# A Macaron transformer block on one core: a new table of merge weights for two streams, one value bank for two head groups, one query projection instead of two, and a fourth scores bank for the first ticks

## The chip, the cores and the metric

One core of a Trainium2 chip runs the whole program. The metric is the device time of one execution in microseconds; lower is better.

## The reference

The input is 16 sequences of 512 tokens by 128 features, in fp32. Each sequence goes through six residual steps, each behind a layer norm:

The rotary step needs, for each query, the projection and the same projection with the two halves of a head swapped.

## The kernel before

**Stages.** The body is written as stages, each a Python generator that every engine walks: `ffn` (14 ticks), `attn0` (10), `pre` (6: norm, query, key and value products, rotary, and a split of queries and keys into three bf16 parts), `heads` (66: the 16 small heads), `moe` (20: output product, norm, gate, 12 units of a w1 and a w3 product, each with its w2 products two ticks later) and `linear` (7). A tick is what stands between two `yield`s. The first three ticks of all but `heads` are a front: statistics on VectorE, a root on GpSimd, the normalised tile on VectorE, four transposes on TensorE, a copy on ScalarE. In `moe` the front is ticks 2 to 4 and unit k is tick 6 + k.

**Two streams.** Sequences are worked in two streams, 0 and 1 (called A and B here), half a round apart. In each of 8 turns A does ffn, attn0, ffn, pre, heads, moe, linear, pre, heads, moe, and B does heads, moe, linear, pre, heads, moe and then ffn, attn0, ffn, pre of its next sequence. Turns 1 to 6 are a hardware loop. Before turn 0, B's first four stages run alone; in the last turn B has only its first six.

**The merge.** `weave` (L396 to L408) makes one order of the two streams' ticks: each tick has a weight, from `FFN_W`, `ATTN0_W`, `PRE_W`, `HEADS_W`, `MOE_W`, `LINEAR_W`, and the next tick is that of the stream whose sum of weights would be the lower. Every engine walks the same order, and each engine's queue is strictly in order, so a tick that waits on an engine holds what stands behind it there, of either stream.

**PSUM.** Each stream owns four of the eight banks. In `heads` three are a ring (`RING_BANKS`), and the fourth, `AV`, takes the value products.

**heads.** For each group g of 4 query heads that share a key head, ticks 11g to 11g + 10 are the 11 `mx_unit`s: TensorE writes masked scores into a ring bank (L710, L712), VectorE takes the row maxima (L1277), which frees it. GpSimd splits the maxima into three bf16 parts (L979 to L982), TensorE transposes them (L736), ScalarE copies and issues a DMA that puts them as rows into `Qs`. Ticks 11g + 18 to 11g + 27 are the 10 `t_unit`s: transposed scores (L747) into a ring bank, exp on ScalarE (L898), a causal select on GpSimd (L995). Then `av_quad` multiplies by the values (L759) into `AV`; after a group's third, ScalarE copies `AV` to `OT` (L905), four transposes (`tr4`, L516) turn it back into `AV`, and `normalize` divides on VectorE (L1284, L1285). The next group's first `av_quad` waits for that (L754). The first tick of `heads` (weight 19.5) waits until the DMAs that stack `Qs` and `Ks` have landed: SP issues one of them after the first projection (L484), the others after each part.

**pre.** TensorE computes the swapped queries with weights of their own (`w_qs`, L692) into one bank and the queries (`w_q`, L693) into another. VectorE multiplies the first by the sine (L1241), the second by the cosine (L1242), adds them (L1244), does the same for the keys, and takes the parts' rests (L1255, L1259), with copies on ScalarE between; L1262 copies the values to `Vp`.

## Time and profile before

| | |
|---|---|
| median of 3 runs | 4248.83 us (4243.27 to 4253.24) |
| the profiled execution | 4246.25 us, of it 4244.5 us span |
| PE busy | 3563.4 us, 84% |
| DVE busy | 2597.1 us, 61% |
| ACT busy | 1732.7 us, 41% |
| POOL busy | 1205.5 us, 28% |
| mean granted TensorE clock | 0.951 of 2.4 GHz |

Busy time is the time in which at least one instruction of the engine runs. A TensorE instruction's end is modelled and includes the pipeline, so a busy TensorE is not one at its peak. An fp32 product of 512 columns has two records. The clock is granted at one of two levels, 1.2 or 2.4 GHz; the column gives the mean of a stretch as a share of 2.4. Turn 3, on which the rows below dwell, runs from 1680.7 to 2203.3 us. What stands in it, by the order of the instructions:

| us | stream A | stream B |
|---|---|---|
| to 1703.0 | ffn 0 to 5 | its stacking DMAs are on their way |
| 1703.0 to 1788.9 | ffn, attn0, ffn | heads |
| 1788.9 to 1806.7 | pre | moe 0 to 5 |
| 1806.7 to 1826.8 | DMAs on their way | moe 6 to 11 alone |
| 1826.8 to 1875.6 | heads 0 to 37 | moe 12 to 19, linear |
| 1875.6 to 1894.8 | heads 38 to 49 | pre |
| 1894.8 to 1908.8 | heads 51 to 63 alone | DMAs on their way |
| 1908.8 to 1924.9 | heads 65, moe 0 to 5 | heads 0 to 18 |
| 1924.9 to 1945.5 | moe 6 to 8 | heads 19 to 24 |
| 1945.5 to 2007.6 | moe 9 to 19, linear | heads 25 to 65, moe 0 and 1 |
| 2007.6 to 2021.7 | pre | moe 2 to 5 |
| 2021.7 to 2041.6 | DMAs on their way | moe 6 to 11 alone |
| 2041.6 to 2203.3 | heads, moe | moe 12 to 19, ffn, attn0, ffn, pre |

### The profile page before, as it was taken

To read this page: it belongs to the slowest core of one execution; us is meant where nothing else is said; L and a number is where in the kernel's file an instruction comes from. 1 tells how busy PE (TensorE), PEld (TensorE's weight loads), DVE (VectorE), ACT (ScalarE), POOL (GpSimd) and SP (SyncE) were. 2 spreads that over 40 slices of the span, in tenths; PEclk is the share of its full clock that TensorE was granted. 3 is DMA by queue.
4 is the path that set the end of the run, shared out by engine and by line. 5 is a ranking of instruction groups with operands and counts; after the bars stand their busy time and mean duration, and the time that the engine had idled before them with its cause. 6 is when DMAs were issued, how large, how long until landed. Compare 5 with 4: busy or idle time off the path is not lost.

```text
span 4244.5 us, 74868 instructions
## 1 busy us (share of the span) xinstructions
PE 3563.4 (84%) x22373; PEld 2144.2 (51%) x22692; DVE 2597.1 (61%) x7345; ACT 1732.7 (41%) x3123; POOL 1205.5 (28%) x2308
## 2 busy tenths in 40 slices
PE   5888898888888888888888888888888888888788
PEld 3544555445554455544555445544455544555454
DVE  5664656646566565665656656666566665666654
ACT  1434444343344443444434444244442444434444
POOL 0133321332223332233312333123331233222333
PEclk9998999989999999999999999999999999999999
DMA  1000000100001000010010100101001000000000
GB/s 53 18 16 18 18 3 19 21 14 18 9 14 23 12 18 18 6 32 2 19 21 5 30 3 17 21 11 24 8 12 21 16 19 16 4 18 16 16 16 6
DMA packets 54563, 68.94 MB, mean 16 GB/s; under 512 B 6728, under 2 KB 52176, under 8 KB 52496
## 3 DMA queue, kind: packets, MB, share of 16 engines
q1 hardware_dynamic: 52208, 62.17, 7.4%
q8 instruction: 199, 3.26, 0.3%
q14 instruction: 236, 1.93, 0.2%
q10 hardware_dynamic: 1920, 1.57, 0.1%
HBM read 9.20 MB, written 4.19 MB: 3 GB/s over the span
## 4 chain that ended last, share of the span: by engine, by line
PE 60%; DVE 20%; issue 7%; ACT 5%; DMA 3%; POOL 3%; SPq 1%; ACTq 1%; DVEq 0%; POOLq 0%
PE bank L665 7%; PE bank L671 6%; PE bank L759 6%; PE bank L682 6%; PE bank L554 5%; PE bank L563 5%; DVE nmax L1277 4%; PE bank L747 4%; PE bank L710 4%; PE bank L516 3%; PE bank L712 2%; DVE stats L1044 2%; DVE X L1228 1%; POOL roots L931 1%; ACT work L898 1%
## 5 line engine op out<-in xcount | busy, mean ns | idle before, releaser
L1277 DVE TENSOR_REDUCE nmax<-bank 128x1 f32<-128x512 f32 (+3 forms) x1408 | 852.1, 638 | 334.0 <-PE bank L712 321.4
L898 ACT ACTIVATE work<-bank 128x512 f32<-128x512 f32 x1280 | 736.9, 596 | 654.9 <-PE bank L747 467.2
L995 POOL TENSOR_SCALAR_AFFINE_SELECT work<-work 128x256 f32<-128x256 f32 (+1 forms) x1280 | 465.4, 367 | 1099.8 <-ACT work L898 1085.9
L959 POOL TENSOR_TENSOR work<-work 128x512 f32<-128x512 f32 x384 | 487.2, 1269 | 961.6 <-DVE work L1211 483.4
L747 PE MATMUL bank<-Qs,Ks 128*128 128x512 bf16 x1919 | 433.7, 302 | 138.3 <-DVE nmax L1277 103.4
L710 PE MATMUL bank<-Ks,Qs 128*128 128x384 bf16 (+3 forms) x1929 | 488.7, 303 | 69.6 <-DVE nmax L1277 61.2
L1211 DVE SCALAR_TENSOR_TENSOR work<-work,bank 128x512 f32<-128x512 f32 x384 | 263.8, 687 | 462.5 <-PE bank L671 442.1
L665 PE MATMUL bank<-xT,w 128*128 128x512 f32 x768 | 424.9, 636 | 83.9 <-ACT work L860 82.5
L682 PEld LDWEIGHTS bank<-w,work 128*128 128x128 f32 x3072 | 400.7, 192 | 161.9 <-issue 153.4
L712 PE MATMUL bank<-causalb,identb 128*128 128x128 bf16 x2048 | 397.3, 223 | 38.2 <-DMA Qs<-Qs 27.9
L857 ACT ACTIVATE work<-bank 128x512 f32<-128x512 f32 x384 | 228.5, 595 | 462.1 <-PE bank L665 462.1
L682 PE MATMUL bank<-w,work 128*128 128x128 f32 x3072 | 407.0, 275 | 0.9 <-POOL work L959 0.5
L671 PE MATMUL bank<-xT,w 128*128 128x512 f32 x768 | 399.3, 602 | 3.0 <-DVE work L1211 3.0
L759 PE MATMUL bank<-work,Vp 128*32 128x512 f32 (+3 forms) x4096 | 370.8, 458 | 30.5 <-POOL work L995 25.0
L931 POOL TENSOR_TENSOR roots<-sums,minus_half 128x4 f32<-128x4 f32 (+1 forms) x128 | 152.1, 1188 | 703.9 <-DVE sums L1052 280.7
L747 PEld LDWEIGHTS bank<-Qs,Ks 128*128 128x128 bf16 x2048 | 163.5, 99 | 365.8 <-DVE nmax L1277 187.8
L563 PEld LDWEIGHTS bank<-W,work 128*128 128x128 f32 x2048 | 270.6, 194 | 115.9 <-issue 97.1
L1127 DVE SCALAR_TENSOR_TENSOR X<-bank,wroute,X 128x128 f32<-128x128 f32 x960 | 267.9, 343 | 66.2 <-PE bank L563 65.8
L710 PEld LDWEIGHTS bank<-Ks,Qs 128*128 128x128 bf16 x2048 | 204.4, 100 | 202.6 <-DVE nmax L1277 73.6
L807 ACT ACTIVATE work<-bank,b 128x512 f32<-128x512 f32 x256 | 176.0, 687 | 276.0 <-PE bank L554 274.6
L554 PE MATMUL bank<-xT,W 128*128 128x512 f32 x512 | 282.7, 639 | 0.0
L563 PE MATMUL bank<-W,work 128*128 128x128 f32 x2048 | 275.7, 278 | 1.6 <-DVE X L1127 1.6
(155 smaller groups left out, 4425.7 us busy)
## 6 DMA issues: line engine op xcount, KB each, us to landing
Qs<-Qs SPq DMA_DIRECT2D x64, 384.0 KB
Qs<-q_part SPq DMA_DIRECT2D x96, 128.0 KB
Ks<-k_part SPq DMA_DIRECT2D x288, 32.0 KB
Xin<-in_x SPq DMA_DIRECT2D x16, 256.0 KB, 6.0
out_x<-X SPq DMA_DIRECT2D x16, 256.0 KB, 2.3
w<-in_w SPq DMA_DIRECT2D x3, 768.0 KB
Qs<-nmaxT ACTq DMA_DIRECT2D x128, 12.0 KB
Qs<-Qs SPq DMA_DIRECT2D x32, 48.0 KB
```

The costliest lines, as they stand in the source:

```text
L554: mm(bank[:, S0[s] + e % 2, :], W1[:, e, :], x, start=True, stop=True).then_inc(z_ready[s].sem, 1)
L563: i = mm(bank[:, (Y1, Y0)[d % 2][s], t * P:(t + 1) * P], hT[s][:, d % 2, t * P:(t + 1) * P], W2[:, d, :], start=True, stop=True)
L665: mm(bank[:, S0[s], :], w13[:, 0, e, c * P:(c + 1) * P], x, start=True, stop=True)\
L671: mm(bank[:, S1[s], :], w13[:, 1, e, c * P:(c + 1) * P], x, start=True, stop=True)\
L682: i = mm(bank[:, (Y1, Y0)[e % 2][s], t * P:(t + 1) * P], gT[s][:, u % GR, t * P:(t + 1) * P], w2[:, e, c, :], start=(c == 0 and t == 0), s ...
L710: mm(bank[:, b, c * w:(c + 1) * w], Qs[s][:, g * REP + j, t * P:w], Ks[s][:, g, 0:w], start=True, stop=True)
L712: i = mm(bank[:, b, c * w + t * P:(c + 1) * w], identb[:, :], causalb[:, :], start=False, stop=True, skip_group_check=True)
L747: i = mm(bank[:, b, col:col + (T - q0) * P], Ks[s][:, g, kt * P:(kt + 1) * P], Qs[s][:, g * REP + j, q0 * P:], start=True, stop=True)
L759: i = mm(bank[32 * j:32 * j + 32, AV[s], q0 * P:], Vp[s][:, kt, g, :], E[s][:, (g * TU + u) % RING, col:col + (T - q0) * P], start=(kt == ...
L898: A(E[s][:, m % RING, :], bank[:, ring_bank(("t", (g, u)), s), :], ACT.Exp, scale=float(HD) ** -0.5).then_inc(e_ready[s].sem, 1)
L959: G.tensor_tensor(gT[s][:, u % GR, :], upT[s][:, u % 2, :], h1T[s][:, u % 2, :], ALU.mult)\
L1277: V_.tensor_reduce(nmax[s][:, g % 2, heads[0]:heads[0] + c, t], src, AX_X, ALU.max, negate=True).then_inc(mx_used[s].sem, 1)
```

## The change

**Merge weights.** The six tables get other numbers (`FRONT_W`, a part of five of them, too), and in `weave` the second stream starts 12 units ahead. The sum over a stream's turn was 514.6 and is 472.0; `HEADS_W` stays.

**One bank for two groups.** Groups 2p and 2p + 1 write their value products into different columns of one `AV` bank, with the denominators in columns 16 and 17 of each 32 (`DEN`). The copy to `OT`, the four transposes, and the reciprocal come once for a pair; the division is two instructions on a pair; the copy into `Vp` is two instructions of half the size.

**One query projection.** The product with `w_qs` is gone. VectorE makes the sine product in two instructions of 64 partitions, each reading the other half of the one projection.

**A lent bank.** Ring uses in ticks 0 to 21 of `heads` may take the `AV` bank as a fourth one.

**What moves: place 1, TensorE at the turn's end.** Before, from B's last query products (key product, then the value product L698) to B's first scores (L710). L682 and the like are the MoE's w2 products, L441 is the loop's branch, L529 are products that only keep the engine at work, L516 transposes, L548 the gate, L554 and L563 the experts:

order
L694 MATMUL bank<-xT_1,mproj 64x512
L682 MATMUL bank<-w2,work_0 128x128 x4
L698 MATMUL bank<-mproj,xT_1 128x32 x4
L682 MATMUL bank<-w2,work_0 128x128 x4
L441 UNCONDITIONAL_BRANCH
L529 MATMUL bank<-zeros,identb 128x512 x6
...
L516 MATMUL bank<-ident,XN_0 128x128 x4
L548 MATMUL bank<-Wg,xT_0 128x8 x4
L554 MATMUL bank<-xT_0,W1 128x512 x2
...
L563 MATMUL bank<-W2,work_0 128x128 x4
L554 MATMUL bank<-xT_0,W1 128x512
...
L710 MATMUL bank<-Ks_1,Qs_1 128x512


Now (here L678, L684, L695 are the MoE's products, L722 and L724 the scores, L542 the keep-warm products, L529 the transposes):

order
L710 MATMUL bank<-mproj,xT_1 128x32 x4
L678 MATMUL bank<-xT_0,w13 128x512
L684 MATMUL bank<-xT_0,w13 128x512
L695 MATMUL bank<-w2,work_0 128x128 x4
...
L695 MATMUL bank<-w2,work_0 128x128 x12
L454 UNCONDITIONAL_BRANCH
L542 MATMUL bank<-zeros,identb 128x512 x4
...
L722 MATMUL bank<-Ks_1,Qs_1 128x512
L724 MATMUL bank<-causalb,identb 128x128
...
L542 MATMUL bank<-zeros,identb 128x512 x2
...
L529 MATMUL bank<-ident,XN_0 128x128 x4
L722 MATMUL bank<-Ks_1,Qs_1 128x512


Before, one tick of A's MoE and six of its ffn stood between B's value product and B's scores. Now it is five ticks of the MoE (ticks 15 to 19) and two of the ffn, and B's first three score ticks stand ahead of the ffn's transposes.

**Place 2, TensorE from A's first `pre` to its `heads`.** Before (L665, L671, L682 are B's MoE unit):

order
L698 MATMUL bank<-mproj,xT_0 128x32 x4
L665 MATMUL bank<-xT_1,w13 128x512
L671 MATMUL bank<-xT_1,w13 128x512
...
L665 MATMUL bank<-xT_1,w13 128x512
...
L682 MATMUL bank<-w2,work_1 128x128 x4
...
L710 MATMUL bank<-Ks_0,Qs_0 128x512
L712 MATMUL bank<-causalb,identb 128x128
...
L665 MATMUL bank<-xT_1,w13 128x512
L671 MATMUL bank<-xT_1,w13 128x512
L682 MATMUL bank<-w2,work_1 128x128 x4
L710 MATMUL bank<-Ks_0,Qs_0 128x512


Now:

order
L705 MATMUL bank<-xT_0,mproj 128x512
L706 MATMUL bank<-xT_0,mproj 64x512
...
L678 MATMUL bank<-xT_1,w13 128x512
L684 MATMUL bank<-xT_1,w13 128x512
L695 MATMUL bank<-w2,work_1 128x128 x4
L710 MATMUL bank<-mproj,xT_0 128x32 x4
...
L678 MATMUL bank<-xT_1,w13 128x512
L684 MATMUL bank<-xT_1,w13 128x512
L695 MATMUL bank<-w2,work_1 128x128 x4
...
L695 MATMUL bank<-w2,work_1 128x128 x8
...
L722 MATMUL bank<-Ks_0,Qs_0 128x512
...
L695 MATMUL bank<-w2,work_1 128x128 x4


The units of B's MoE that stand alone between A's value product and A's scores were 0 to 5 (ticks 6 to 11). They are now 5 upward (ticks 11 to 18), and units 0 to 4 stand beside A's `pre`. The same holds at A's second `pre`.

**Place 3, TensorE where B's second `heads` begins**, with the streams' numbers at the names (A is _0, B is _1). Before:

order
L747 MATMUL bank<-Qs_0,Ks_0 128x128
L747 MATMUL bank<-Qs_0,Ks_0 128x384
...
L759 MATMUL bank<-work_0,Vp_0 32x384 x4
L759 MATMUL bank<-work_0,Vp_0 32x128 x4
L710 MATMUL bank<-Ks_1,Qs_1 128x512
L712 MATMUL bank<-causalb,identb 128x128
L516 MATMUL bank<-ident,work_0 128x128 x4
L710 MATMUL bank<-Ks_1,Qs_1 128x512
L712 MATMUL bank<-causalb,identb 128x128
...
L516 MATMUL bank<-ident,heads_out_0 128x128 x4


Now:

order
L722 MATMUL bank<-Ks_0,Qs_0 128x384
L724 MATMUL bank<-causalb,identb 128x128
L722 MATMUL bank<-Ks_1,Qs_1 128x512
L724 MATMUL bank<-causalb,identb 128x128
...
L722 MATMUL bank<-Ks_0,Qs_0 128x384
L724 MATMUL bank<-causalb,identb 128x128
...
L762 MATMUL bank<-Qs_0,Ks_0 128x512
L722 MATMUL bank<-Ks_1,Qs_1 128x512
L724 MATMUL bank<-causalb,identb 128x128
...
L722 MATMUL bank<-Ks_0,Qs_0 128x256
...
L762 MATMUL bank<-Qs_0,Ks_0 128x512
L776 MATMUL bank<-work_0,Vp_0 32x384 x4


Before, A's `heads` was at its last transposes (L516) when B's began. Now it is at tick 40, and from there to its end each tick of it has one of B's beside it; ticks 25 to 39 of A stand alone ahead of that, while B's DMAs are on their way. The MoE that follows in A has B's ticks 26 to 65 beside it, where it had 3 to 56.

Across a turn, the fronts of A's and B's `linear` and of B's `ffn` now stand beside ticks 3 to 9 of the other stream's `heads` (B's `linear` and `ffn`) or beside the first ticks of a MoE (A's `linear`). Before, they stood beside ticks 23 to 30 or 54 to 60 of `heads`.

## Rows read from the trace of the kernel before

**Rows 1.** The page: busy time, and the chain that ended last.
```profile
PE 3563.4 (84%) x22373; PEld 2144.2 (51%) x22692; DVE 2597.1 (61%) x7345; ACT 1732.7 (41%) x3123; POOL 1205.5 (28%) x2308
...
PE 60%; DVE 20%; issue 7%; ACT 5%; DMA 3%; POOL 3%; SPq 1%; ACTq 1%; DVEq 0%; POOLq 0%
```

**Rows 2.** Turn 3 by stretch: length, busy PE, PEld, DVE, ACT, POOL, clock.
```profile
1677.90:1703.00 25.10, 13.35 (x50) 8.56 (x51) 11.60 (x43) 4.40 (x8) 1.01 (x1) 0.59 0.41 83
...
1788.90:1806.70 17.80, 14.61 (x66) 8.35 (x65) 11.80 (x48) 2.89 (x5) 2.73 (x2) 0.81 0.02 4
1806.70:1826.80 20.10, 14.83 (x58) 7.96 (x58) 14.19 (x34) 8.33 (x16) 6.34 (x5) 1.00 0.41 73
...
1875.60:1894.80 19.20, 14.92 (x106) 7.56 (x104) 13.39 (x36) 9.40 (x18) 5.92 (x15) 0.94 0.06 16
1894.80:1908.80 14.00, 9.08 (x70) 3.45 (x70) 1.31 (x4) 7.22 (x14) 4.51 (x12) 0.84 0.57 103
1908.80:1924.90 16.10, 12.53 (x87) 8.21 (x90) 13.78 (x35) 1.78 (x3) 1.91 (x5) 0.89 0.02 6
1924.90:1945.50 20.60, 14.08 (x64) 7.11 (x64) 11.21 (x25) 8.12 (x15) 5.65 (x13) 0.83 0.01 2
...
2007.60:2021.70 14.10, 10.38 (x43) 5.01 (x43) 9.29 (x37) 1.82 (x3) 2.65 (x2) 0.88 0.02 5
2021.70:2041.60 19.90, 14.63 (x57) 7.91 (x57) 13.74 (x33) 8.33 (x16) 6.33 (x5) 1.00 0.40 75
...
sum 522.20, PE 441.59 PEld 266.65 DVE 322.36 ACT 216.38 POOL 150.77; mean PE 19.20 PEld 11.59 DVE 14.02 ACT 9.41 POOL 6.56
```

**Rows 3.** The chain of waits over the turn's end.
```profile
1674.37 0.87 PE bank L693 x2
1675.27 0.69 DVE work L1241
...
1682.08 0.27 DVE Vp L1262
...
1683.56 4.93 issue
...
1692.51 1.13 PE bank L516 x4
```

**Rows 4.** Timeline at one set of transposes.
```profile
1909.06 0.42 PEld L516 LDWEIGHTS bank<-ident,work 128*128 128x128 f32 x4
...
1909.45 0.10 PEld L710 LDWEIGHTS bank<-Ks,Qs 128*128 128x128 bf16 x1
```

**Rows 5.** Groups by line: transposes, their copy, a rotary product.
```profile
L516 PE MATMUL bank<-ident,work 128*128 128x128 f32 x512 | 82.5, 286 | 10.3 <-ACT work L905 10.3
...
L905 ACT ACTIVATE work<-bank 128x512 f32<-128x512 f32 x128 | 76.4, 597 | 83.1 <-PE bank L759 82.5
...
L516 PEld LDWEIGHTS bank<-ident,work 128*128 128x128 f32 x512 | 58.4, 147 | 20.1 <-ACT work L905 18.9 <-issue 0.6
...
L1247 DVE TENSOR_TENSOR work<-bank,cossink 32x512 f32<-32x512 f32 x32 | 21.7, 679 | 0.4
```

**Rows 6.** Waits: TensorE for a bank of the ring.
```profile
PEld bank L747 <- DVE nmax L1277: 187.8, 231, 3.8
```

**Rows 7.** Timeline: VectorE beside GpSimd, and TensorE's wait.
```profile
1927.87 1.27 POOL L959 TENSOR_TENSOR work<-work 128x512 f32<-128x512 f32 x1 [1.53 <-DVE work L1211]
1928.04 1.12 DVE L1092 TENSOR_TENSOR tie<-tie,rank 128x16 f32<-128x16 f32 x1
...
1930.86 0.31 PE L710 MATMUL bank<-Ks,Qs 128*128 128x128 bf16 x1 [2.99 <-DVE nmax L1277]
```

**Rows 8.** Busy time by stretch, three places.
```profile
1821.56:1826.77 5.21, 5.21 (x26) 3.30 (x25) 1.36 (x3) 2.17 (x4) 2.53 (x2) 1.00 0.39 79
...
111.30:131.70 20.40, 11.47 (x49) 7.38 (x48) 11.74 (x40) 5.15 (x8) 1.01 (x1) 0.75 0.43 82
4149.00:4191.10 42.10, 33.72 (x288) 14.63 (x292) 17.01 (x33) 25.07 (x45) 16.18 (x50) 0.96 0.03 9
```

More of the change, by code:

```diff
@@ L128, in macaron_kernel @@
     AV_AT = {av_tick(g, v): (g, v) for g in range(KV) for v in range(QUADS)}
-    OTURN_AT = {oturn_tick(g): g for g in range(KV)}
-    RING_USES = []
+    OTURN_AT = {oturn_tick(2 * p + 1): p for p in range(PAIRS)}
+    USES = []
     for k in range(HEADS):
-        RING_USES += [("mx", MX_AT[k])] if k in MX_AT else []
-        RING_USES += [("nmax", NMAX_AT[k])] if k in NMAX_AT else []
-        RING_USES += [("t", T_AT[k])] if k in T_AT else []
+        USES += [(k, ("mx", MX_AT[k]))] if k in MX_AT else []
+        USES += [(k, ("nmax", NMAX_AT[k]))] if k in NMAX_AT else []
+        USES += [(k, ("t", T_AT[k]))] if k in T_AT else []
+    LENT = RING_BANKS
+    LENT_UNTIL = av_tick(0, 0) - 2
+    oldest, last_in, RING_BANK, RING_PREVIOUS = list(range(RING_BANKS + 1)), {}, {}, {}
+    for k, use in USES:
+        if k >= LENT_UNTIL and LENT in oldest:
+            oldest.remove(LENT)
+        b = oldest.pop(0)
+        oldest.append(b)
+        RING_BANK[use], RING_PREVIOUS[use] = b, last_in.get(b)
+        last_in[b] = use
     def ring_bank(use, s):
-        return RING0[s] + RING_USES.index(use) % RING_BANKS
+        return RING0[s] + RING_BANK[use]
     T_UNITS = [("first", j) for j in range(REP)] + [("third", 0), ("third", 2)] + [("rest", j) for j in range(REP)]
@@ L399, in weave @@
             ahead = [[(w, program) for weights, program in stream for w in weights] for stream in streams]
-            walked = [0.0 for _ in ahead]
+            walked = [0.0, -12.0][:len(ahead)]
             while any(ahead):
@@ L691, in pre @@
                 pe.wait_ge(xT_ready[s].sem, xT_ready[s].at(f, 1))
-                mm(bank[:, S1[s], :], w_qs, x, start=True, stop=True).then_inc(proj_ready[s].sem, 1)
                 mm(bank[:, S0[s], :], w_q, x, start=True, stop=True).then_inc(proj_ready[s].sem, 1)
@@ L760, in av_quad @@
                                E[s][:, (g * TU + u) % RING, col:col + (T - q0) * P],
-                               start=(kt == 0), stop=True, skip_group_check=True)
+                               start=(kt == 0 and g % 2 == 0), stop=True, skip_group_check=True)
                     i.then_inc(av_done[s].sem, 1)
@@ L1030, in _ @@
             for stream in range(2):
-                V_.memset(Vp[stream][:, :, :, HD:HD + 1], 1.0)
+                for b in range(2):
+                    V_.memset(Vp[stream][:, :, b::2, DEN + b:DEN + b + 1], 1.0)
             dve.wait_ge(loaded.sem, 16 * len(loads))
@@ L1238, in pre @@
                 yield from front(f, s, X[s], True, True)
-                dve.wait_ge(proj_ready[s].sem, proj_ready[s].at(n, 2))
-                V_.tensor_tensor(rope_b[s][:, :], bank[:, S1[s], :], sinq[:, :], ALU.mult)
+                dve.wait_ge(proj_ready[s].sem, proj_ready[s].at(n, 1))
+                for here, there in halves:
+                    V_.tensor_tensor(rope_b[s][here, :], bank[there, S0[s], :], sinq[there, :], ALU.mult)
                 V_.tensor_tensor(rope_a[s][:, :], bank[:, S0[s], :], cosq[:, :], ALU.mult).then_inc(rope_mul[s].sem, 1)
```

104 lines of the change are left out of this document (55 added, 49 removed).

## Prediction

> **What bounds the kernel now.** I read the page first. TensorE is busy for 84% of the span and holds 60% of the chain that ended last; VectorE holds 20% of it at 61% busy [rows 1]. So TensorE's queue sets the time, in part by its own work and in part by what it waits for. Then I cut turn 3 into 23 stretches at the places where a stage of one stream begins or ends [rows 2]. Their sum row gives 441.6 us busy of 522.2, so TensorE is idle for 80.6 us of a turn. The idle time isn't spread evenly. It sits where a norm's front, a `pre`, or a MoE's first units have little of the other stream beside them, and the clock falls there too (0.59 in the first stretch, 0.81, 0.84, 0.83, 0.88 in others). Where both streams have steady work there is none: two MoE units alone fill 5.21 us of 5.21 [rows 8]. The question for a new merge is therefore which waits it puts beside which work.
>
> **The removed work.** I cost it against the profiled execution, 4246.25 us (2.6 us under the median shown).
>
> The swapped projection takes 0.87 us of TensorE [rows 3] in each of 32 `pre`s: 27.8 us. The four transposes of a group hold its weight path for 0.39 us, from 1909.06 to the next load at 1909.45 [rows 4]; half of 128 such sets go: 25.0 us. Together 52.8 us. Of a turn TensorE is busy for 441.6 of 522.2 us [rows 2], and where it waits, less work before the wait gives nothing, so I take 85% of it: **-45 us** (bounds 0 and -52.8).
>
> Ahead of those transposes TensorE's two rows waited 10.3 and 18.9 us for the copy to `OT` [rows 5]. The two may overlap; half goes with half the copies: -5 to -15, I take **-10**. ScalarE loses 64 copies of 597 ns [rows 5] and VectorE 64 reciprocals. ScalarE is at 41% [rows 1], so its 38 us is hidden.
>
> VectorE gets one instruction more in each `pre`. The sine product is now two of 64 partitions; a key product on 32 partitions takes 679 ns [rows 5], as long as the 0.69 us of the one on 128 [rows 3], so each half costs the whole. In the query chain that is +0.69 against -0.87 for the projection that isn't waited for: nothing. Where VectorE's queue is the bound it would be up to +22 us; at 61% busy [rows 1] I take none of it.
>
> The lent bank and the missing wait at a pair's second group act on waits for the ring and for `AV`. The ring wait is large, 187.8 us on one row alone [rows 6], but it ends when VectorE gets to its maxima. Another bank lends slack and makes no maximum faster, and it is there for 22 of 66 ticks only. Bounds 0 and -63 (a third of that row); I take **-10**, near the lower end: such a wait, 2.99 us in [rows 7], lasts until VectorE is done with something else.
>
> **The merge**, by the turn, from [rows 2]:
>
> 1. *The turn's end*, 1677.9 to 1703.0: 25.1 us, 13.35 busy, clock 0.59. The wait runs through a stall of 4.93 us with no releaser as the loop goes round, then statistics, root and norm, to the transposes at 1692.51 [rows 3]. That chain stays. After it, 10.5 us of ffn run with the clock mostly low and nothing of B beside them; now B's scores stand in between. B's DMAs may be the last to land there, but five MoE ticks ahead of the norm cover them. Bounds 0 and -10.3 (the clock's share, 0.41 of 25.1); I take -5.
> 2. *Two of A's `pre`s beside B's MoE*, 1788.9 to 1826.8 and 2007.6 to 2041.6: idle 3.2 + 5.3 and 3.7 + 5.3, clock 0.19 of 17.8 and 0.12 of 14.1, in all 22.6 us. Today both fronts wait together and then the MoE's first units wait alone. Now the MoE's front stands beside the ffn's experts, its units 0 to 4 fill A's front, and the units left alone are of the kind that filled 5.21 of 5.21 us [rows 8]. What stays is VectorE's rotary chain, 7.1 us from 1675.27 to the end of 1682.08 [rows 3], ahead of the MoE's next product. Bounds 0 and -22.6; I take -10.
> 3. *B's second `pre`, the wait for its DMAs, and the start of its `heads`*, 1875.6 to 1945.5: idle 4.3, 4.9, 3.6 and 6.5, clock 0.06 of 19.2, 0.16 of 14.0, 0.11 of 16.1 and 0.17 of 20.6, in all 28.0 us. Today A's `heads` ends alone and B's first scores meet the front and the routing of A's MoE. Now A's ticks 25 to 39, with scores and exps in each, cover the DMAs, and two `heads` share the queue after. Bounds 0 and -28.0; I take -11.
> 4. *What is late next*: three fronts (B's `linear` and `ffn`, A's `linear`) move to where the other stream has ticks of some 0.3 us each. The nearest row where fronts meet is 2007.6 to 2021.7, idle 3.7 of 14.1. Bounds 0 and +3 x 8.9 (the wait of item 1 from the stall at 1683.56 to 1692.51); I take +4 each, +12.
> 5. *GpSimd against VectorE*: a comparison of 16 columns on VectorE took 1.12 us, and ended with the 1.27 us multiply of GpSimd that had begun 0.17 us ahead of it; TensorE's bank wait was 2.99 us [rows 7]. A's rotary adds and rests, six with both inputs in SBUF, now stand beside MoE units that each have such a multiply. Bounds 0 and +4 x 6 x 1.1 = +26; I take +3, since each can meet one only where it has just begun.
>
> The Trainium skill (SBUF — State Buffer, Who interferes with whom) has the pair of ports that the two engines share as an exclusive lock: whoever starts first keeps it for the whole instruction, and a VectorE instruction with two SBUF inputs takes part. By that rule the trace's 1.12 us is such a wait, and it speaks against this change: every rotary instruction that meets a multiply would stand to its end, toward the +26 of item 5 and not the 3.
>
> Sum of the five: -11 us a turn. Seven turns are whole, and the last has half of the places: 7.5 x -11 = **-83 us**.
>
> *The two ends.* Before turn 0 B's DMAs have only two ticks of A's ffn in front of them and not six; in 111.3 to 131.7 TensorE was busy for 11.47 us [rows 8], of which I give back 6. In the last turn A's `heads` runs alone from tick 3 and not 23. Ticks 23 to 65 alone took 42.1 us, about 1 us a tick [rows 8]; 20 more, most of them scores alone, would take some 14, for 7 less in MoE ticks beside them. Together **+13 us** (bounds 0 and +27).
>
> Sum: -45 - 10 - 10 - 83 + 13 = -135, from 4246.25 to 4111, or 4114 on the median's scale. I forecast **4110 us**, 3.3% faster.
>
> **The rivals.**
>
> *The merge is worth nothing*, only the work goes. For it: idle time that is moved may come back at once, as two in-order queues share one limit. Then the time is 4246 - 65 + 13 = 4194, some **4195 us**. Chance 0.16.
>
> *The merge is worth much more*: 28.0 and 22.6 us go almost whole, and the fronts cost little, for -30 a turn. For it: TensorE had 80.6 us of idle time. Against it: the rotary chain and the loop's stall are still there. 4246 - 65 - 225 + 13 = 3969, **3970 us**. Chance 0.16.
>
> *VectorE's chains stop both streams.* Place: ticks 23 to 39 of A behind B's rotary chain, and MoE units 4 to 9 behind A's. Before, ticks 44 to 54 of `heads`, which need no maximum, stood behind B's chain; now each tick there needs one from the queue in which 7.1 us of rotary work stands [rows 3], and the ring has three banks. If the whole 7.1 us is waited for in all four `pre`s of a turn and the gains of items 1 to 3 are gone, the merge costs about +20 a turn: 4246 - 65 + 150 + 13 = 4344, **4345 us**. The point from which it decides: the work and the ends give -52, so the merge must cost over 7 us a turn. Against it: B's first `pre` stood beside MoE units already and that stretch was well filled. Chance 0.12.
>
> *A part does nothing*: the lent bank may never be waited on. That is within the forecast (10 us).
>
> **How the numbers follow.** The forecast has 0.56, with a range of its own of 4050 to 4165. The range of 3985 to 4225 holds it, the rival at 4195, and the upper half of the one at 3970, and leaves out the slower one. A difference under 0.2%, 8 us, can't be told from none here. Faster: 0.56 + 0.16 + 0.16 less 0.03 for what falls near the old time, 0.85; same 0.03; slower 0.12.
>
> **What would show it.** In the new profile: 32 pairs of query-projection records where there were 64 and 256 transposes of `OT` where there were 512; a turn of some 504 us; TensorE's idle time in a turn down from 80.6 to near 70; MoE units alone ahead of A's `heads` with 2.6 us each and no wait; the transposes of B's `linear` and `ffn` waiting longer than before. The forecast is wrong if the rows of VectorE's maxima hold more of TensorE's waits in ticks 23 to 39 than the stretch 1875.6 to 1908.8 lost, if B's first score tick waits for its DMAs by several us at the turn's start, or if the turn isn't shorter by 10 us.

## The result, and the profile after

The changed kernel takes **3963.48 us** (median of four runs, 3962.5 to 3968.11) where the kernel before took 4247.25 beside it. The ratio is 0.9332, with a 95% interval of 0.9318 to 0.9347: 6.7% faster, 284 us. The forecast was 4110 us with a range of 3985 to 4225, so the sign was right and the time lies below the range, 22 us under its lower bound and near the rival "the merge is worth much more" (3970 us).

The parts of the change that the runs below take apart, cut to their core (`...` stands for lines left out; giving each group its own copy again also takes its transposes, waits, reciprocal and division):

```diff
-    FRONT_W = [3.5, 4.5, 3]
+    FRONT_W = [3.5, 3.82, 3]
-    MOE_W = [4, 3] + FRONT_W + [3] + [3.5] * (NU + 2)
+    MOE_W = [3.67, 2.87] + FRONT_W + [2.77] + [2.41] * (NU + 2)
...
-    PRE_W = FRONT_W + [2.5, 3, 3]
+    PRE_W = FRONT_W + [2.85, 1.46, 1.01]
...
-            walked = [0.0 for _ in ahead]
+            walked = [0.0, -12.0][:len(ahead)]
...
-                mm(bank[:, S1[s], :], w_qs, x, start=True, stop=True).then_inc(proj_ready[s].sem, 1)
...
-                    if k in AV_AT and AV_AT[k][1] == QUADS - 1:
+                    if k in AV_AT and AV_AT[k][1] == QUADS - 1 and AV_AT[k][0] % 2:
...
-                V_.tensor_tensor(rope_b[s][:, :], bank[:, S1[s], :], sinq[:, :], ALU.mult)
+                for here, there in halves:
+                    V_.tensor_tensor(rope_b[s][here, :], bank[there, S0[s], :], sinq[there, :], ALU.mult)
```

The page after has these lines on the engines and on the chain of waits [rows 1]. The profiled execution took 3968.11 us, its span was 3966.4:

```profile
span 3966.4 us, 74013 instructions
...
PE 3473.6 (88%) x22079; PEld 2066.8 (52%) x22372; DVE 2633.4 (66%) x7347; ACT 1690.6 (43%) x3059; POOL 1202.3 (30%) x2308
...
PE 66%; DVE 18%; issue 6%; ACT 4%; POOL 3%; DMA 1%; ACTq 1%; SPq 1%; DVEq 0%; POOLq 0%
```

TensorE's share of the span is 88% where it was 84%, and of the chain 66% where it was 60%. The mean granted clock is 0.966 where it was 0.951. With two levels, 1.2 and 2.4 GHz, that is 2 x 0.034 x 3966.4 = 270 us at the lower one, where it was 2 x 0.049 x 4244.5 = 416.

Turn 3 now runs from 1584.4 to 2068.9, cut where a stage of either stream begins [rows 2]. Columns are the stretch, its length, busy time and count of each engine, the granted clock, and the DMAs:

```profile
1584.40:1620.70 36.30, 32.55 (x219) 20.98 (x224) 30.08 (x92) 12.81 (x21) 5.41 (x17) 0.96 0.05 15
...
1680.60:1722.40 41.80, 36.53 (x160) 21.32 (x161) 29.09 (x76) 15.98 (x30) 16.35 (x13) 1.00 0.18 37
1722.40:1738.70 16.30, 12.88 (x84) 8.81 (x85) 12.80 (x34) 1.75 (x5) 2.84 (x6) 0.90 0.00 1
1738.70:1773.10 34.40, 25.31 (x178) 10.69 (x179) 26.25 (x57) 15.53 (x27) 10.29 (x28) 0.95 0.28 55
...
1922.10:2004.30 82.20, 73.20 (x535) 44.66 (x543) 55.87 (x172) 39.05 (x70) 20.41 (x59) 0.96 0.02 5
...
2028.70:2068.90 40.20, 32.89 (x148) 20.41 (x147) 26.48 (x69) 13.81 (x26) 14.55 (x11) 0.96 0.20 40
sum 484.50, PE 429.15 PEld 257.01 DVE 327.32 ACT 210.96 POOL 150.31; mean PE 33.01 PEld 19.77 DVE 25.18 ACT 16.23 POOL 11.56
```

The turn is 484.5 us long and was 522.2. TensorE is idle for 55.4 us of it, where it was 80.6 (both traces lack over 1% of their matmul records: they have 22373 where the weight loads are 22692, and 22079 where these are 22372, so both idle times are somewhat too high). A's first `pre` lies in the stretch from 1680.6 to 1722.4, with the clock at 1.00; its first half before had 0.81 [rows 2]. The first stretch is the turn's start, where 25.1 us had 13.35 of work before. The stretches with the clock under 1.00 are the turn's two ends and the places where B's `linear` and `pre`, or its `ffn` and `attn0`, stand beside A's `heads`.

Over the turn's end, some instructions of VectorE and then some of TensorE, each with its start, its length, and the idle time ahead of it [rows 3]:

```profile
2048.32 0.68 DVE L1267 TENSOR_TENSOR work<-work 32x512 f32<-32x512 f32 x1
...
2066.57 1.13 DVE L1244 SCALAR_TENSOR_TENSOR X<-bank,wroute,X 128x128 f32<-128x128 f32 x4 [1.77 <-PE bank L695]
2071.11 0.87 DVE L1060 BATCH_NORM_STATS2 stats<-Xin 128x6 f32<-128x128 f32 x4 [3.42 <-issue]
...
2073.86 1.11 DVE L1084 TENSOR_SCALAR XN<-Xin,mv,roots 128x128 f32<-128x128 f32 x4 [1.19 <-POOL roots L946]
...
2065.29 1.16 PE L695 MATMUL bank<-w,work 128*128 128x128 f32 x8 [0.47 <-POOL work L974]
2069.33 1.49 PE L542 MATMUL bank<-zeros,identb 128*128 128x512 bf16 x3 [2.88 <-DMA Qs<-Qs]
2070.61 0.63 PE L722 MATMUL bank<-Ks,Qs 128*128 128x512 bf16 x1
...
2075.03 0.66 PE L529 MATMUL bank<-ident,XN 128*128 128x128 f32 x4 [2.21 <-DVE XN L1084]
```

B's rotary products and sums on VectorE (L1258 to L1267) are done 18 us ahead of A's last update of `X`, and the whole chain, to the copy into `Vp`, is done at 2058.0, 8.6 us ahead of it. The stall as the loop goes round is still there, 3.42 us where it was 4.93, and so are the statistics and the norm. But TensorE has B's scores from 2070.61 on, and waits 2.88 and 2.21 us where one wait held it from the last MoE unit to 1692.51 before [rows 3].

TensorE's waits for a norm, first before, then after. Columns are the sum, how often, and the longest:

```profile
PE bank L516 <- DVE XN L1068: 80.9, 25, 9.4
...
PE bank L516 <- DVE XR L1068: 49.9, 17, 4.2
...
PE bank L516 <- DVE XR L1071: 15.5, 16, 2.4
```

```profile
PE bank L529 <- DVE XN L1084: 31.7, 27, 3.9
...
PE bank L529 <- DVE XR L1084: 23.3, 25, 4.2
...
PE bank L529 <- DVE XR L1087: 2.1, 1, 2.1
```

Together 146.3 us before and 57.1 after. Most of that is the turn's end and A's `pre`s, not the fronts that item 4 of the prediction moved. In turn 3, TensorE's transposes for B's `linear` and B's `ffn` waited for nothing before (1862.61 and 2077.48) and wait 0.55 us each now (1731.03 and 1928.49). Those for A's `linear` waited 0.71 us (2000.65) and wait 0.90 (1872.55).

### The profile page after: what moved, and what is told of

It is laid out like the page before. It is cut to its first block, busy times and chain, and to the rows that moved or that the text cites. A ratio compares the mean times of both kernels' runs of the same rounds, so it can differ in the third digit from the quotient of the medians.

```text
span 3966.4 us, 74013 instructions
## 1 busy us (share of the span) xinstructions
PE 3473.6 (88%) x22079; PEld 2066.8 (52%) x22372; DVE 2633.4 (66%) x7347; ACT 1690.6 (43%) x3059; POOL 1202.3 (30%) x2308
## 4 chain that ended last, share of the span: by engine, by line
PE 66%; DVE 18%; issue 6%; ACT 4%; POOL 3%; DMA 1%; ACTq 1%; SPq 1%; DVEq 0%; POOLq 0%
PE bank L776 8%; PE bank L684 7%; PE bank L678 7%; PE bank L695 6%; PE bank L567 6%; PE bank L762 6%; PE bank L576 6%; PE bank L722 5%; DVE nmax L1295 4%; PE bank L529 2%; PE bank L542 2%; PE bank L724 2%; DVE stats L1060 1%; ACT work L915 1%; DVE XN L1084 1%
## 5 line engine op out<-in xcount | busy, mean ns | idle before, releaser
L722 PE MATMUL bank<-Ks,Qs 128*128 128x128 bf16 (+3 forms) x1937 | 506.4, 306 | 85.7 <-DVE nmax L1295 55.5
L695 PEld LDWEIGHTS bank<-w,work 128*128 128x128 f32 x3072 | 406.0, 195 | 175.9 <-issue 151.8
L762 PE MATMUL bank<-Qs,Ks 128*128 128x256 bf16 (+3 forms) x1930 | 438.1, 302 | 62.7 <-DVE nmax L1295 41.4
L678 PE MATMUL bank<-xT,w 128*128 128x512 f32 x768 | 413.4, 620 | 78.9 <-ACT work L877 78.3
L695 PE MATMUL bank<-w,work 128*128 128x128 f32 x3072 | 412.7, 279 | 6.9 <-POOL work L974 6.9
L684 PE MATMUL bank<-xT,w 128*128 128x512 f32 x768 | 408.4, 614 | 8.4 <-DVE work L1227 7.6
L724 PE MATMUL bank<-causalb,identb 128*128 128x128 bf16 x2048 | 399.4, 223 | 10.7 <-issue 7.0
L776 PE MATMUL bank<-work,Vp 128*32 128x512 f32 (+3 forms) x4096 | 369.8, 457 | 20.9 <-POOL work L1010 16.2
L722 PEld LDWEIGHTS bank<-Ks,Qs 128*128 128x128 bf16 x2048 | 205.7, 101 | 296.6 <-DVE nmax L1295 134.9
L762 PEld LDWEIGHTS bank<-Qs,Ks 128*128 128x128 bf16 x2048 | 161.1, 99 | 245.5 <-DVE nmax L1295 123.1
```

The lines of the kernel that those rows point to most:

```text
L678: mm(bank[:, S0[s], :], w13[:, 0, e, c * P:(c + 1) * P], x, start=True, stop=True)\
L684: mm(bank[:, S1[s], :], w13[:, 1, e, c * P:(c + 1) * P], x, start=True, stop=True)\
L695: i = mm(bank[:, (Y1, Y0)[e % 2][s], t * P:(t + 1) * P], gT[s][:, u % GR, t * P:(t + 1) * P], w2[:, e, c, :], start=(c == 0 and t == 0), s ...
L722: mm(bank[:, b, c * w:(c + 1) * w], Qs[s][:, g * REP + j, t * P:w], Ks[s][:, g, 0:w], start=True, stop=True)
L724: i = mm(bank[:, b, c * w + t * P:(c + 1) * w], identb[:, :], causalb[:, :], start=False, stop=True, skip_group_check=True)
L762: i = mm(bank[:, b, col:col + (T - q0) * P], Ks[s][:, g, kt * P:(kt + 1) * P], Qs[s][:, g * REP + j, q0 * P:], start=True, stop=True)
```

## The experiments

Each ratio is to the kernel before as it ran beside that run, with a 95% interval. Each interval is 5 to 10 us wide on either side, and a difference between two runs carries both.

| run | what it is | median us | ratio, interval |
|---|---|---|---|
| `w_only` | before + weights and head start | 3998.4 | 0.9416 [0.9403, 0.9428] |
| `old_w` | after, without them | 4224.4 | 0.9943 [0.9929, 0.9957] |
| `no_pair` | after, copy and transposes per group | 3994.7 | 0.9403 [0.9381, 0.9426] |
| `no_loan` | after, no lent bank | 3995.1 | 0.9411 [0.9396, 0.9426] |
| `two_proj` | after, two projections | 3963.4 | 0.9324 [0.9305, 0.9343] |
| `new_first` | before + new merge, steps 0 to 120 | 4326.3 | 1.0172 [1.0153, 1.0191] |
| `new_second` | the same, steps 121 to 318 | 4242.2 | 0.9985 [0.9974, 0.9997] |
| `new_third` | the same, from step 319 | 4233.0 | 0.9952 [0.9936, 0.9967] |
| `end_late` | after, item 1 undone | 4035.9 | 0.9498 [0.9485, 0.9511] |
| `pre_old` | after, item 2 undone | 4125.9 | 0.9713 [0.9700, 0.9726] |
| `both_old` | after, both undone | 4192.0 | 0.9875 [0.9858, 0.9892] |
| `offset0` | after, head start 0 | 4169.9 | 0.9815 [0.9800, 0.9830] |
| `head8` | after, head start 8 | 4102.2 | 0.9655 [0.9639, 0.9671] |
| `head16` | after, head start 16 | 4182.2 | 0.9836 [0.9817, 0.9855] |
| `moe35` | after, old MoE weights | 4123.9 | 0.9705 [0.9691, 0.9718] |
| `k_psum` | after, rotated key left in its bank | 3952.1 | 0.9313 [0.9293, 0.9332] |
| `qk_psum` | the same, and the query's first rest | 3955.7 | 0.9320 [0.9305, 0.9335] |
| `two_k` | `k_psum`, two projections | 3925.4 | 0.9254 [0.9234, 0.9275] |

**Which part holds the gain.** `w_only` has the six tables and the -12 alone; `old_w` is the changed kernel with `walked = [0.0 for _ in ahead]` and the old tables.

> The kernel before with the new weights and the offset of -12 alone; two projections, a bank copy for each group and a ring of three stay. Theory 1 (the merge was the mis-sized term): of the 284 us gained some 200 to 225 come with the weights alone, so 4022 to 4047 us, ratio 0.947 to 0.953, and the turn's end keeps VectorE's rotary chain ahead of the MoE's last units, with TensorE waiting under 4 us for the norm. Theory 2 (the parts other than the merge were mis-sized): the merge gives the 70 to 100 us of the forecast, 4150 to 4180 us, ratio 0.977 to 0.984. Theory 3 (the parts need each other): under 60 us here and under 80 for the run with the old weights, the two together far from 284.

> The changed kernel with the old weights and no offset: one projection, shared bank and lent bank alone. Theory 1: the forecast's terms for the removed work, the copies and the lent bank hold, -65 us, at most -85: 4160 to 4190 us, 5% over the changed kernel. Theory 2: -180 us or more, 4070 us or less. Theory 3: -20 to -80, with the run of the weights alone also small.

The merge alone is worth 250 us, more than theory 1 had, and all the rest 24 us on the old merge and 3998.4 - 3963.5 = 35 us on the new one. Theories 2 and 3 are out; theory 1 names the right term, but both of its numbers were missed. The merge was the mis-sized term, and the rest had been taken too high at 65.

**The rest, one part at a time.**

```diff
 no_loan
-    LENT_UNTIL = av_tick(0, 0) - 2
+    LENT_UNTIL = 0
...
 no_pair
-                    if k in AV_AT and AV_AT[k][1] == QUADS - 1 and AV_AT[k][0] % 2:
+                    if k in AV_AT and AV_AT[k][1] == QUADS - 1:
...
```

> The changed kernel with a bank copy and a set of transposes for each group again (128 sets and copies where the change has 64), new weights, one projection and lent bank kept. Theory 1: it loses what the forecast gave to the pairs, 25.0 us of transposes at 85% and some 10 us of waits for the copy, +25 to +40 us over the changed kernel. Theory 2: +80 us or more, since every wait for the copy to OT stands in a queue that both streams share.

> The changed kernel with the ring of three banks all through (no lent bank). Theory 1: the loan was worth a few us of the 10 that the forecast put on it and the missing wait, +2 to +12 us. Theory 2: it was the large one of the bounds (0 to 63 us), +30 us or more, and the waits of the maxima's turns on the row for nmax grow by as much.

Without the pairs the kernel loses 31 us (theory 1), without the loan 32 (theory 2), and without both (and without the single projection) 35. So each of the two, with the single projection beside it, gives 3 or 4 us over `w_only`, and all together give the 35. With the loan go TensorE's waits for VectorE's maxima ahead of the transposed scores: 73.0 us in `w_only` and 39.0 in `no_pair`, 75.2 in `no_loan` and 41.4 after. TensorE's busy time is 3541.5 us in `w_only` and 3514.2 in `no_loan`, which has the pairs and the single projection; the two weren't told apart, and the mean clock is lower there (0.960 for 0.970). Why each alone gives so little is open. No run has the pairs or the loan alone with two projections, so that a cost of the single projection may hide in the 3 or 4 us.

```diff
 two_proj
+                mm(bank[:, S1[s], :], w_qs, x, start=True, stop=True).then_inc(proj_ready[s].sem, 1)
...
+                V_.tensor_tensor(rope_b[s][:, :], bank[:, S1[s], :], sinq[:, :], ALU.mult)
```

> The changed kernel with the swapped projection again (64 projections of queries and not 32), all else kept. Theory F (the forecast's terms for the work hold): it loses 85% of 27.8 us, +24 us, with VectorE's extra half product given back for nothing. Theory V (VectorE's chain is what the pre waits for, so that the projection was covered by it): within 8 us of the changed kernel, or faster, since VectorE has 32 instructions of 0.69 us less.

The 32 projections can come back for nothing, as theory V had it. The mean clock is higher with them, 0.977 where it was 0.966, and the time is the same.

**Where in the turn.** Old and new merge have walked the same steps of both streams at two points of a turn, after 121 and after 319 steps, so that one can be followed up to there and the other from there.

```diff
 new_second (old and new are the two merges' orders)
+            for k in old[:121] + new[121:319] + old[319:]:
+                next(ahead[k].pop(0))
```

> The kernel before, with the new merge in each turn up to its 121st step, where both merges have walked the same steps of A (44) and of B (77), and the old merge from there. The weights alone gave 250 us. Theory P (the gain lies in the places that the forecast named, each under-sized): the traces of before and of the weights alone show this stretch some 12 us shorter a turn, so -60 to -105 us, 4143 to 4188 us, less what the late B ahead of it (old merge at the end of the turn before) costs: its heads now start at A's ffn step 1 with their DMAs not yet covered. Theory E (the end of a turn alone, whose chain the forecast kept, carries most of it): under -40 us here, since VectorE's rotary chain of B still ends the turn before.

> The kernel before, with the new merge from step 121 to step 319 alone (A's first heads to its second; items 2 in its second half and 3 of the forecast). Theory P: the traces show it 13 to 16 us shorter a turn, eight times: -105 to -125 us, 4123 to 4143 us. Theory E: -40 us or less, with the rest of the gain at the turn's end.

> The kernel before, with the new merge from step 319 to the turn's end alone (B's ffn, attn0 and pre beside A's heads and MoE, and VectorE's rotary chain of B ahead of A's last MoE units). Theory P: -10 to -30 us, since this stretch is only 3 us shorter in the traces, plus what the next turn gets from an early B. Theory E: -120 us or more, as the stall, the norm and the rotary chain no longer stand in a row in seven turns.

`new_first` missed both theories by its sign; `new_second` (7 us) fits only E and `new_third` (16 us) only P. In `new_first` TensorE's longest waits are these:

```profile
PE bank L725 <- DMA Qs<-Qs: 143.4, 16, 14.4
PE bank L723 <- DMA Qs<-Qs: 135.0, 8, 18.3
```

The joint itself costs: the new merge puts eight MoE ticks of B between A's `pre` and A's `heads`, the old one puts six there and has the `pre` five MoE ticks earlier. New first and old behind it leaves one tick, and TensorE stands 14.4 us at A's first scores until the DMAs into `Qs` have landed, and up to 18.3 us at B's. In turn 3 of `new_second` TensorE comes from B's MoE tick 11 beside A's first `pre` to the same tick beside the second in 196.0 us, where it took 214.9, and then stands 14.41 us at A's scores; the turn is 520.5 us long where it was 522.0. The merge can't be priced in such pieces; places have to be undone within it.

```diff
 end_late
+                assert ks.endswith("BAABABABABABAAAAA")
+                ks = ks[:-17] + "AAAAAABABABABABBA"
 pre_old
+                assert ks[97:122] == "BABAABABAABABABBABABABAAB"
+                ks = ks[:97] + "AAAAAABABABABABABAABBBBBB" + ks[122:]
```

These are the streams of the last 17 steps of a turn (B's `pre` and A's MoE 9 to 19), and of the 25 steps of B's MoE 0 to 11 with A's ffn (or linear) and `pre`; the second is done at both places of a turn. Neither run brings back the whole place as it was. In `end_late` B's `heads` still begin behind two ticks of the ffn, where the old merge had six. In `pre_old` B's MoE ticks 12 to 18 still stand ahead of A's `heads`, so that 13 ticks are alone there and not six, and six ticks of the ffn (at the second place, of `linear`) have no tick of B beside them.

> The changed kernel with one place of the merge undone: at the end of each of the seven turns B's pre stands beside A's MoE steps 15 to 19 as before, and not 10 to 14. Theory L (item 1 was mis-sized: the end of a turn is where an early pre pays, by VectorE's rotary chain out of the way and by DMAs landed before the heads): +10 to +17 us a turn over the changed kernel, 4035 to 4085 us, with a wait of 10 us or more before B's first score step. Theory S (it is worth the 5 us of the forecast): +35 us or less, under 4000 us.

> The changed kernel with item 2 undone: A's two pres stand beside B's MoE steps 2 to 5 as before, followed by steps 6 to 11 alone, and not beside steps 6 to 10; steps 12 to 18 still stand ahead of A's heads. Theory L: item 2 was near its upper bound of 22.6 us, +60 to +150 us. Theory S: it was worth the 10 us a turn of the forecast or less, +25 to +80 us.

> The changed kernel with items 1 and 2 both undone (B's pre beside A's MoE steps 15 to 19, A's pres beside B's MoE steps 2 to 5). Theory A (the two places add up, and hold nearly all of the merge's gain): 3963 + 72 + 162 = 4198 us within 10, and the 26 us that are left to the run with the old weights (4224) are what items 3 to 5 and the ends are worth together. Theory X (they lean on each other): over 4225 us or under 4160 us.

Item 1 undone costs 72 us, 10.3 in each of seven turns; item 2 undone costs 162 us, 20.3 in each of eight. `pre_old` lies 12 us over theory L's range. Together they cost 228 us, and 235 was their sum, so they add up (theory A). But the 10.3 and 20.3 us are what it costs to put these steps back inside the new merge, and not what the new merge gained there. In `end_late` the turn begins so on TensorE:

```profile
1593.91 1.14 PE L702 MATMUL bank<-w,work 128*128 128x128 f32 x8
1596.58 1.02 PE L549 MATMUL bank<-zeros,identb 128*128 128x512 bf16 x4 [1.53 <-issue]
1615.07 0.61 PE L729 MATMUL bank<-Ks,Qs 128*128 128x512 bf16 x1 [17.46 <-DMA Qs<-Qs]
```

B's heads follow two steps after A's last MoE unit; with the `pre` only just done they wait 17.46 us for its DMAs. Over the run TensorE's waits on that row are 142.8 us, 18.7 at most. The changed kernel with the whole old merge, `old_w`, has these lines instead:

```profile
PE bank L529 <- DVE XN L1084: 87.5, 18, 10.8
...
PE bank L722 <- DMA Qs<-Qs: 33.8, 10, 4.5
```

So the old merge waited at the turn's end for the norm, 10.8 us at most, and not for the DMAs. `both_old` has 142.5 us of the wait for DMAs too. That it is 32 us faster than `old_w` (4192 against 4224) compares two different sets of waits and is no price of items 3 to 5. In `pre_old` the mean clock is 0.936, so that 2 x 0.064 x 4122.8 = 528 us pass at the lower level and not 270. Around A's `pre` and B's MoE (L715 and L716 are the projections, L688 and L694 a unit's products):

```profile
1740.88 1.12 PE L539 MATMUL bank<-ident,XR 128*128 128x128 f32 x4 [2.93 <-DVE XR L1094]
...
1743.80 1.91 PE L715 MATMUL bank<-xT,mproj 128*128 128x512 f32 x2
...
1750.00 1.02 PE L694 MATMUL bank<-xT,w 128*128 128x512 f32 x2
1754.49 2.08 PE L688 MATMUL bank<-xT,w 128*128 128x512 f32 x2 [3.47 <-ACT work L887]
1756.36 1.92 PE L694 MATMUL bank<-xT,w 128*128 128x512 f32 x2
```

The front waits 2.93 us, and the second unit 3.47 us for ScalarE, whose copies of the parts stand between the pieces of VectorE's chain. The same pair of products takes 1.02 us at 2.4 GHz (from 1749.0 to 1751.4 the clock is 1.00) and 1.92 at 1.2 (from 1756.3 to 1758.3 it is 0.50). After the change the MoE's steps beside the `pre` are units with all their products, where here they are the norm's front and the gate, and the clock in the same stretch is 1.00. VectorE's chain is waited for there as well, through ScalarE, but for less:

```profile
1701.63 1.13 PE L678 MATMUL bank<-xT,w 128*128 128x512 f32 x2 [2.02 <-ACT work L877]
...
1705.82 1.13 PE L678 MATMUL bank<-xT,w 128*128 128x512 f32 x2 [1.31 <-ACT work L877]
```

How much of the gain is the clock can be read from two runs whose traces have all matmul records, `old_w` and `no_loan`, which differ in the merge and the loan. The span falls from 4218.5 to 3992.5 us and TensorE's busy time from 3569.7 to 3514.2. So a quarter of the 226 us is less busy time, which is what the clock can have given, and the rest is idle time that is gone.

**What the table's numbers do.**

```diff
 offset0, head8, head16
-            walked = [0.0, -12.0][:len(ahead)]
+            walked = [0.0 for _ in ahead]
... (-8.0 in head8, -16.0 in head16)
 moe35
+    MOE_W = [4, 3] + FRONT_W + [3] + [3.5] * (NU + 2)
```

> The changed kernel without the head start of 12 for B, all weights kept. Theory H (the head start makes the distances from a pre to its heads and from a pre to the MoE's end): +100 to +200 us, most of the merge's gain. Theory W (the weights make it, the head start only shifts): +40 us or less.

> The changed kernel with the old weights of the MoE alone (3.5 for a unit, not 2.41), head start kept. A MoE then has a third less of its units beside each step of the other stream's heads. Theory H: +40 us or less. Theory W: +80 us or more.

> The changed kernel with B's head start at 8 and not 12. A's pres then begin at B's MoE step 4 with one unit less between them and A's heads (17 steps, not 18), B's last pre at A's step 10 and not 8. Theory D (the gain sits in the distances, which 8 nearly keeps): +5 to +50 us over the changed kernel. Smooth in the head start (206 us for 12): +69 us or more.

> The changed kernel with B's head start at 16. A's pres begin at B's MoE step 7, B's last pre at A's step 7, and B's front of linear or ffn starts ahead of A's heads. Theory D: within 30 us of the changed kernel on either side, as both distances stand (six units for VectorE's chain before the heads' DMAs must have landed), with a wait for DMAs at A's first score step of 1 to 5 us. Smooth in the head start: 60 us faster.

Both kinds are needed: 206 us go without the head start, 160 us without the MoE's weights. At a head start of 8 the kernel is 139 us slower, which lies in the open range "69 us or more" of a smooth effect but is twice its 69, and at 16 it is 219 us slower, which neither expectation had. TensorE's waits in `head16`:

```profile
PE bank L678 <- ACT work L877: 103.0, 71, 3.4
PE bank L684 <- DVE work L1227: 74.2, 33, 3.1
```

The second line is 7.6 us in the changed kernel; here a MoE unit's second product waits up to 3.1 us for VectorE, three times in turn 3. Each time VectorE's queue has the two normalised tiles of a `pre`'s norm ahead of it, 2.05 and 1.10 us, and the gate's last steps. The rotary chain isn't among them. At 8 it is VectorE's maxima that are waited for ahead of the transposed scores, 103.6 us where it was 41.4. So the gain follows neither the head start smoothly nor the two distances alone, since every value moves dozens of places. Which of them costs what at 8 and 16 stays open.

**VectorE behind GpSimd** (item 5). After the change, A's `pre` on VectorE, and GpSimd's multiply beside it:

```profile
1701.80 0.69 DVE L1272 TENSOR_TENSOR work<-work,q_part 128x512 f32<-128x512 f32 x1
1702.40 1.75 DVE L1272 TENSOR_TENSOR work<-work,k_part 32x512 f32<-32x512 f32 x1
...
1702.09 1.52 POOL L974 TENSOR_TENSOR work<-work 128x512 f32<-128x512 f32 x1 [6.21 <-DVE work L1227]
```

The first rest of the key takes 1.75 us where 0.68 is its length. GpSimd's multiply, which had begun ahead of it, ended at 1703.61, 0.54 us before it did; that too took 1.52 us and not 1.27. In turn 3 it is so in three of the four `pre`s; in the one beside A's `heads` the instruction takes 0.67. Over the run, by shape:

```profile
L1272 DVE TENSOR_TENSOR work<-work,k_part 32x512 f32<-32x512 f32 x32 | 46.4, 1449 | 0.1
...
L1276 DVE TENSOR_TENSOR q_part<-work,q_part 128x512 bf16<-128x512 f32 x32 | 24.3, 759 | 0.0
```

The first row's mean before was 676 ns, the second's 691. `k_psum` writes the rotated key to the bank that the key product came from, so that this instruction reads one input from PSUM:

```diff
-                V_.tensor_tensor(rope_ka[s][:, :], rope_ka[s][:, :], rope_kb[s][:, :], ALU.add)
+                V_.tensor_tensor(bank[0:HK, Y0[s], :], rope_ka[s][:, :], rope_kb[s][:, :], ALU.add)
```

(ScalarE's copy of the key reads the bank too.) `qk_psum` puts the query's first rest into the bank that the swapped projection used to take:

```diff
-                qk = ((rope_a, q_part, q_rest), (rope_ka, k_part, k_rest))
+                qk = ((rope_a[s][:, :], q_part, bank[:, S1[s], :]), (bank[0:HK, Y0[s], :], k_part, k_rest[s][:, :]))
```

> The changed kernel with the rotated key left in its bank, so that VectorE's first rest of the key (the row of 32 whose mean went from 676 to 1449 ns) reads one input from PSUM and one from SBUF, and not two from SBUF. Theory G (VectorE stands behind GpSimd's multiply only with two SBUF inputs, and TensorE waits for that chain): the row is back under 800 ns, VectorE is busy 20 to 25 us less, and the time falls by 5 to 25 us. Theory G0 (the wait is real but lies beside other work): the row falls and the time stays within 5 us. Theory N (the longer row has another cause): the row stays at 1.4 us.

> k_psum, with the first rest of the query left in the bank that the swapped projection used to take, so that the last rest of the query too reads one input from PSUM. Theory G: the row that went from 759 to 913 ns is back at 0.69 us, VectorE is busy some 7 us less than in k_psum, and the time is 10 to 25 us under the changed kernel. Theory G0: VectorE is busy less and the time stays within 5 us of the changed kernel, so that the 11 us of k_psum were scatter.

The two rows in `k_psum`:

```profile
L1276 DVE TENSOR_TENSOR q_part<-work,q_part 128x512 bf16<-128x512 f32 x32 | 29.2, 913 | 1.7
...
L1272 DVE TENSOR_TENSOR work<-bank,k_part 32x512 f32<-32x512 f32 x32 | 21.5, 672 | 0.1
```

The key's row is back at 672 ns, and VectorE is busy 18.3 us less. The query's last rest went from 759 to 913 ns and is at 683 in `qk_psum`, where it too has an input in PSUM. The time is 11 us lower in `k_psum` and 8 us in `qk_psum`, with intervals that overlap the changed kernel's. Theory G holds for the rows; on the time it is worth 8 to 11 us at most, no more than the scatter of these runs. By the Trainium skill (SBUF — State Buffer, Who interferes with whom) a VectorE instruction with two SBUF inputs contends with a GpSimd instruction that reads SBUF, one with a single SBUF input doesn't, and the one that starts second is blocked to the other's end. The 1449 and the 672 ns agree.

**A version that beats both.** `two_k` is `k_psum` with the swapped projection back, by the edit of `two_proj`.

> k_psum with the swapped projection given back (VectorE has 32 instructions less, TensorE 32 matmul pairs more). Theory V (VectorE's chain is waited for, the projection lies beside it): within 8 us of k_psum, 3944 to 3960 us. Theory F (with the collision gone TensorE's own work counts again): +15 to +24 us over k_psum.

It fell outside both theories: 27 us faster than `k_psum` and 38 us (1%) faster than the changed kernel, with intervals apart (`k_psum` was run beside another set of runs; by the ratios it is 25 us). Turn 3 of `k_psum` and then of `two_k`, from B's second `pre` beside A's `heads`, in three stretches between the same steps:

```profile
1729.80:1741.80 12.00, 8.70 (x49) 3.50 (x48) 10.43 (x30) 3.78 (x7) 4.00 (x10) 1.00 0.01 3
1741.80:1755.90 14.10, 10.27 (x53) 4.43 (x50) 9.91 (x19) 5.79 (x10) 1.88 (x5) 0.64 0.33 53
1755.90:1766.70 10.80, 9.70 (x85) 4.14 (x85) 6.45 (x11) 6.27 (x11) 4.12 (x14) 1.00 0.46 102
```

```profile
1717.50:1730.40 12.90, 9.60 (x51) 3.92 (x50) 10.49 (x30) 3.81 (x7) 3.99 (x10) 1.00 0.02 7
1730.40:1740.80 10.40, 6.29 (x53) 2.92 (x51) 9.37 (x18) 5.68 (x10) 2.03 (x5) 1.00 0.27 51
1740.80:1751.50 10.70, 9.61 (x84) 4.16 (x83) 6.07 (x11) 6.13 (x11) 3.92 (x13) 1.00 0.61 117
```

In the middle stretch both wait for VectorE's queue, where the rotary chain stands ahead of a maximum. The chain is the same. But in `two_k` TensorE has 0.86 us more to do ahead of it, and VectorE one instruction less in it:

```profile
1741.95 0.38 PE L722 MATMUL bank<-Ks,Qs 128*128 128x512 bf16 x1
...
1746.15 0.59 PE L751 MATMUL bank<-identb,nparts 128*12 128x128 bf16 x4 [3.76 <-DVE nmax L1295]
```

```profile
1730.54 0.38 PE L723 MATMUL bank<-Ks,Qs 128*128 128x512 bf16 x1
...
1733.93 0.39 PE L752 MATMUL bank<-identb,nparts 128*12 128x128 bf16 x4 [2.96 <-DVE nmax L1295]
```

The wait is 3.76 us with one projection and 2.96 with two. In the stretch with the longer wait the mean clock is 0.64, in that with the shorter it is 1.00, and the stretch takes 14.1 or 10.4 us. Over the whole run the mean clock goes from 0.965 to 0.981. The three stretches together take 36.9 and 34.0 us; eight turns of that would be 23 of the 27 us. That the clock, and not the wait alone, carries most of it is read from this and not tried by itself. And a higher mean clock isn't enough: between the changed kernel and `two_proj` it rises as well, from 0.966 to 0.977, and TensorE's longest wait on that row falls from 3.9 to 3.1 us, but the time is the same. Why the projection's return gives 27 us only with the key in PSUM is open.

## Why the prediction was wrong

**The step that failed is the sum of the merge**, "-11 us a turn" and -83 us in all. `w_only` measured 250 us for the merge, ends included, or 33 us a turn. Its terms:

- *Item 1, the turn's end*, was -5 with 10.3 as a bound ("That chain stays"). The chain did stay, as the timeline shows, but its wait did not: B's scores run while VectorE stands in the stall and the norm, and TensorE's wait for the norm there, 9.24 us in turn 3 before, became 2.88 us for the last DMA and 2.21 for the norm. I had counted only the ffn ticks after it, at half of the clock's share; the bound of 10.3 left the idle time out. Undoing it costs 10.3 us a turn (`end_late`), with a wait in it that the old merge did not have. That B's DMAs would be covered by five MoE ticks was right but for the 2.88 us.
- *Item 2, two `pre`s beside B's MoE*, was -10 with 22.6 as a bound. Undoing it costs 20.3 us a turn (`pre_old`), with 13 MoE ticks alone behind it where the old merge had six. I had kept the 7.1 us of the rotary chain as a wait. With whole units between its steps about half of it is covered: 2.02 + 1.31 = 3.3 us are waited for at A's first `pre`, and the clock stays at 1.00.
- *Items 3 to 5 and the ends* were -11, +12, +3 and +13 in all, 43 us slower by 7.5 turns. No run prices them. For item 4, "what is late next", the trace has the right sign but a tenth of the size: the three fronts wait 0.55 + 0.55 + 0.90 us where it was 0.71 in all, so 1.3 us a turn more and not 12. Item 5 was right in kind: 3 us a turn, or 22 in all, and 8 to 11 measured at most. Item 3 wasn't measured.
- *The ends*, +13: from the first keep-warm product of a turn to that of the next, the first turn went from 522 to 499 us in `w_only`, and the last, to the span's end, from 476 to 449. That is 51 us less, where 1.5 whole turns would be 49.5, so the term was about 0. The wait ahead of B's very first scores did come, 19.4 us in the changed kernel.

**The removed work**, -45, was too large, and hid a part of the error. The projection was -24 of it and gave 0 (`two_proj`), and with the rotated key in PSUM its removal costs 27 us (`two_k`). The 85% rule asked where TensorE waits, but not what for: in a `pre` it waits for VectorE's chain, which has one instruction more now. "The query chain: +0.69 against -0.87: nothing" had both numbers and stopped there. The transposes, the copies and the lent bank were -21, -10 and -10, and gave 35 together, near their sum of 41; but in these runs neither the pairs nor the loan gives more than 4 us without the other, which no term said.

**The rivals.** "The merge is worth much more" (3970 us, -30 a turn) was the case that came, with 0.16. Its counter-argument, "the rotary chain and the loop's stall are still there", is true and was no argument. The rival of VectorE's chains did not come, but a piece of it did: TensorE's waits for VectorE's maxima ahead of the transposes of the maxima's parts (L736, now L751) grew from 16.6 to 44.2 us, while those ahead of both kinds of scores fell from 164.6 to 96.9. `head16` (4182 us) shows how near such a case lies, though there it is a norm and a gate in VectorE's queue and not the rotary chain.

**What would show it**: the turn was to be 504 us and is 484.5; the idle time near 70 and is 55.4; MoE units ahead of A's `heads` follow each other with 2.6 us and no wait, as said; the transposes of B's `linear` and `ffn` do wait longer than before, as said, but by 0.55 us each. The time fell below the range because the merge's places were each priced by the wait that stays and not by what stands in it.

## What to carry to other kernels

Where two in-order streams share the engines, an idle stretch is priced by what would stand in it, not by whether its cause stays: a chain that nobody waits for costs nothing. To price a place of a new order, undo it within that order rather than splice a piece of it into the old one, and look in the trace for waits that neither order has, since both ways measure a joint as well. Before work is taken off the engine that sets the time, look at what it waits for right behind, since ahead of such a wait 0.87 us of work was free here.
